# Involution with 64x64 diagonal pieces, and the third layer's grouped mix and routing in four token groups

## The edit

In the involution each diagonal matrix is a 128x64 buffer: its upper 64 partitions hold a 64x64 diagonal, and so do its lower 64. A tap becomes two matmuls of 64 rows by 64 columns over 256 pixels. Even taps multiply straight (partitions 0 to 63 into output partitions 0 to 63, 64 to 127 into 64 to 127) into one PSUM bank, odd taps crosswise into another, so that the four matmuls of a pair of taps use the four quarters of the array. The crosswise sum has its halves swapped; ScalarE copies it out (`second`), and when the sum is turned into rows a second matmul with a swapped identity adds it. TensorE takes 30 of the 49 taps, VectorE 19, and 12 diagonal buffers stand in place of 4. The rows of the second pair of images are turned and added one turn later.

The weights of the grouped mix are computed in the second layer's expert stage, after its routing (`GroupedWeights`). The results of the second layer's experts are not added at the end of that stage: the third layer's expert stage loads them back itself, and in four groups of eight blocks adds them, normalises, mixes, adds the mix, normalises again, and routes. ScalarE writes the normalised rows of the mix. The two stages in between are gone. In the third layer the exponential of the two best logits is computed once for all tokens after the routing.

```diff
-    PE_TAPS = 24
+    PE_TAPS = 30
     N = 4
-    with stage(nc, core, "inv", "cleared", "staged", "diag", "diag_used", "v_done", "sum_done", "turned", "added") as (s, buf):
+    Q = P // 2
+    with stage(nc, core, "inv", "cleared", "made", "staged", "diag", "pair_used", "second_sb", "v_done", "sum_done", "turned",
+               "added") as (s, buf):
         pad = [buf(f"pad{u}", [C, PADSIDE, PADSIDE]) for u in range(N)]
         tap = [buf(f"tap{u}", [C, KK]) for u in range(N)]
         acc = [buf(f"acc{u}", [C, SIDE, SIDE]) for u in range(N)]
-        DIAGS = 4
-        diag = [buf(f"diag{u}", [C, C]) for u in range(DIAGS)]
+        second = [buf(f"second{u}", [C, HW]) for u in range(N)]
+        DIAGS = 12
+        diag = [buf(f"diag{u}", [C, Q]) for u in range(DIAGS)]
+        ones_at, swapped = buf("ones_at", [C, Q]), buf("swapped", [C, C])
         img = core.xn_cm[:, :].rearrange("c (b n) -> c b n", b=B)
-        n_dve = KK - PE_TAPS
-        turn_diags, turn_steps = N * PE_TAPS, N * n_dve
+        n_dve, pairs = KK - PE_TAPS, PE_TAPS // 2
+        turn_diags, turn_pairs, turn_steps = N * PE_TAPS, N * pairs, N * n_dve
         square = "p (y x) -> p y x"
 
         def window(u, k):
             return pad[u][:, k // K:k // K + SIDE, k % K:k % K + SIDE]
 
-        def prod(u):
-            return core.ps[:, u * BANK:u * BANK + HW]
+        def prod(u, way):
+            at = (N + u % 2 if way else u) * BANK
+            return core.ps[:, at:at + HW]
 
         def rows(u):
-            return core.ps[:, (N + u) * BANK:(N + u) * BANK + HW]
+            at = 6 * BANK + u * HW
+            return core.ps[:, at:at + HW]
...
-                    for k in range(PE_TAPS):
+                def diagonals(i, u, some):
+                    for k in some:
                         n = u * PE_TAPS + k
-                        if i is not first or n >= DIAGS:
-                            act.wait_ge(s["diag_used"], i * turn_diags + n - DIAGS + 1)
-                        act.activation(diag[n % DIAGS][:, :], core.ident[:, :], ACT.Copy, scale=tap[u][:, k:k + 1])\
+                        if (i is not first or n >= DIAGS) and k % 2 == 0:
+                            act.wait_ge(s["pair_used"], i * turn_pairs + (n - DIAGS) // 2 + 1)
+                        act.activation(diag[n % DIAGS][:, :], ones_at[:, :], ACT.Copy, scale=tap[u][:, k:k + 1])\
                             .then_inc(s["diag"], 1)
 
+                def take_second(i, u, later):
+                    act.wait_ge(s["pair_used"], i * turn_pairs + (u + 1) * pairs)
+                    if later:
+                        act.wait_ge(s["turned"], i * N - N + u + 1)
+                    act.activation(second[u][:, :], prod(u, 1), ACT.Copy).then_inc(s["second_sb"], 1)
+
+                def turn(i):
+                    for u in range(N):
+                        act.wait_ge(s["staged"], i * N + u + 1)
+                        diagonals(i, u, range(0, DIAGS))
+                        if u:
+                            take_second(i, u - 1, i is not first)
+                        elif i is not first:
+                            take_second(i - 1, N - 1, False)
+                        diagonals(i, u, range(DIAGS, PE_TAPS))
+
                 first = 0
-                for u in range(N):
-                    diagonals(first, u)
+                act.wait_ge(s["made"], 6)
+                turn(first)
                 with act.Fori(1, B // N) as i:
-                    for u in range(N):
-                        diagonals(i, u)
+                    turn(i)
+                take_second(B // N - 1, N - 1, False)
 
             @block.tensor
             def _(pe):
                 def products(i, u):
                     if i is not first:
                         pe.wait_ge(s["sum_done"], i * N - N + u + 1)
-                    for k in range(PE_TAPS):
-                        n = u * PE_TAPS + k
-                        pe.wait_ge(s["diag"], i * turn_diags + n + 1)
-                        pe.matmul(prod(u).rearrange(square, y=SIDE), diag[n % DIAGS][:, :], window(u, k),
-                                  start=k == 0, stop=k == PE_TAPS - 1).then_inc(s["diag_used"], 1)
+                    if i is not first or u >= 2:
+                        pe.wait_ge(s["second_sb"], i * N + u - 1)
+                    for m in range(pairs):
+                        wait_turn(pe, s["diag"], i * turn_diags + u * PE_TAPS + 2 * m + 2, core.passed)
+                        for way in range(2):
+                            k = 2 * m + way
+                            d = diag[(u * PE_TAPS + k) % DIAGS]
+                            for q in range(2):
+                                r, o = q * Q, (q ^ way) * Q
+                                last = pe.matmul(prod(u, way)[o:o + Q, :].rearrange(square, y=SIDE), d[r:r + Q, :],
+                                                 window(u, k)[r:r + Q], start=m == 0, stop=m == pairs - 1)
+                        last.then_inc(s["pair_used"], 1)
 
                 def turn_sum(i, u):
+                    pe.wait_ge(s["second_sb"], i * N + u + 1)
                     pe.wait_ge(s["sum_done"], i * N + u + 1)
-                    if i is not first:
-                        pe.wait_ge(s["added"], i * N - N + u + 1)
+                    if i is not first and u % 2 == 0:
+                        pe.wait_ge(s["added"], i * N + u + 2)
                     flat = acc[u][:, :, :].rearrange("c y x -> c (y x)")
                     for h in range(2):
-                        last = pe.transpose(rows(u)[:, h * P:(h + 1) * P], flat[:, h * P:(h + 1) * P], core.ident[:, :])
+                        at = slice(h * P, (h + 1) * P)
+                        pe.matmul(rows(u)[:, at], flat[:, at], core.ident[:, :], start=True, stop=False)
+                        last = pe.matmul(rows(u)[:, at], second[u][:, at], swapped[:, :], start=False, stop=True)
                     last.then_inc(s["turned"], 1)
 
                 def turn(i):
                     products(i, 0)
+                    if i is not first:
+                        turn_sum(i - 1, 2)
+                        turn_sum(i - 1, 3)
                     products(i, 1)
                     products(i, 2)
                     turn_sum(i, 0)
                     turn_sum(i, 1)
                     products(i, 3)
-                    turn_sum(i, 2)
-                    turn_sum(i, 3)
 
                 first = 0
                 turn(first)
                 with pe.Fori(1, B // N) as i:
                     turn(i)
+                turn_sum(B // N - 1, 2)
+                turn_sum(B // N - 1, 3)
...
-                        dve.tensor_tensor(acc[u][:, :, :], acc[u][:, :, :], prod(u).rearrange(square, y=SIDE), ALU.add)\
+                        dve.wait_ge(s["pair_used"], i * turn_pairs + (u + 1) * pairs)
+                        dve.tensor_tensor(acc[u][:, :, :], acc[u][:, :, :], prod(u, 0).rearrange(square, y=SIDE), ALU.add)\
                             .then_inc(s["sum_done"], 1)
 
                 def add_pair(i, pair):
+                    dve.wait_ge(s["turned"], i * N + 2 * pair + 2)
                     for u in (2 * pair, 2 * pair + 1):
-                        dve.wait_ge(s["turned"], i * N + u + 1)
                         out = core.x_rows[:, bass.ds(i * (N * HW) + u * HW, HW)]
                         dve.tensor_tensor(out, out, rows(u), ALU.add).then_inc(s["added"], 1)
 
-                with dve.Fori(0, B // N) as i:
+                dve.sem_inc(s["added"], N)
+                pair_taps(0, 0)
+                pair_taps(0, 1)
+                add_pair(0, 0)
+                with dve.Fori(1, B // N) as i:
                     pair_taps(i, 0)
+                    add_pair(i - 1, 1)
                     pair_taps(i, 1)
                     add_pair(i, 0)
-                    add_pair(i, 1)
+                add_pair(B // N - 1, 1)
...
+class GroupedWeights:
+
+    SIGNALS = ("mix_exped", "mix_shifted", "mix_hot", "mix_turned", "mix_hotT", "mix_mask", "mix_counted", "mix_weff", "mix_rank", "mix_rankT", "mix_rankT_sb", "mix_square", "mix_square_sb", "mix_perm", "mix_wfin", "mix_w_in")
+
...
+    def scalar(self, act):
+        act.wait_ge(self.s["mix_shifted"], 1)
+        act.activation(self.pr[:, :, :], self.lg[:, :, :], ACT.Exp).then_inc(self.s["mix_exped"], 1)
+        act.wait_ge(self.s["mix_square"], 1)
+        act.activation(self.twice[:, :], self.bank(5, C), ACT.Copy).then_inc(self.s["mix_square_sb"], 1)
+        act.wait_ge(self.s["mix_perm"], 1)
+        act.activation(self.core.wfin[:, :], self.bank(6, C), ACT.Copy, scale=self.gain[:, 0:1]).then_inc(self.s["mix_wfin"], 1)
+
+    def tensor(self, pe):
+        pe.wait_ge(self.s["mix_hot"], 1)
+        for q in range(2):
+            pe.transpose(self.bank(q, C, MIX_GROUPS), self.hot[:, q, :], self.core.ident[:, :]).then_inc(self.s["mix_turned"], 1)
+
...
+        pe.wait_ge(self.s["mix_square_sb"], 1)
+        pe.wait_ge(self.s["mix_weff"], 1)
```

(230 more changed lines are left out.)

238 lines of the change are left out of this document (108 added, 130 removed).

## The computation

```python
x = x + _L0_conv_ref(_ln_c(x), ...)          # involution: 49 taps per channel and image
    out = conv_general_dilated(x_r, wgt, window_strides=(1, 1), padding=[(3, 3), (3, 3)],
                               feature_group_count=b * c)      # 7x7, one filter per image and channel
...
t = t + _L1_ffn_ref(_ln_t(t), ...)           # 8 experts, top 2, capacity 640
x = x + _L2_conv_ref(_ln_c(x), L2_conv_conv, L2_conv_S, L2_conv_T)
    w_eff = conv * t_gain[:, None, None, None] * mask[:, :, None, None]
    dense = conv_general_dilated(x_scaled, w_eff, ...)         # 1x1
    p = jnp.argsort(t, stable=True)
    return dense[:, p[p]]
t = t + _L2_ffn_ref(_ln_t(t), ...)           # 8 experts, top 2
```

## Where the time went without the edit

| | us |
|---|---|
| time, median of 3 runs | 2252.32 (2250.95 to 2252.86) |
| the profiled execution's own time | 2252.44 |
| its span in the trace | 2250.7 |
| TensorE busy (matmuls) | 1500.4 (67%) |
| VectorE busy | 1366.6 (61%) |
| ScalarE busy | 863.9 (38%) |
| GpSimd busy | 874.7 (39%) |
| granted TensorE clock, mean of the span | 0.814 of full speed |

### One profiled run, no edit

One profiled execution on the slowest core, in us unless ns is written; L12 is line 12 of the kernel. 1 busy time (PEld: TensorE's weight loads), 2 busy tenths in 40 slices (PEclk: granted clock), 3 DMA queues, 4 the chain that ended last, 5 costly groups with the idle time before them and its releaser, 6 DMA issues. The chain is left out here.

```text
span 2250.7 us, 30593 instructions
## 1 busy us (share of the span) xinstructions
PE 1500.4 (67%) x7272; PEld 1094.0 (49%) x7273; DVE 1366.6 (61%) x2894; ACT 863.9 (38%) x1737; POOL 874.7 (39%) x759
## 2 busy tenths in 40 slices
PE   4499950898075677766766331944329945899993
PEld 2388840798032222222222331944329942799993
DVE  4399972232877999999998770347503358542334
ACT  2288830343055544454444020412103313554441
POOL 1000027455010556566665055530655520371552
PEclk7599955899585899999999655976559976899996
DMA  4600021221201000000000111232112230311224
GB/s 162 257 1 1 0 103 51 67 65 50 74 9 14 0 1 0 0 0 0 0 0 0 67 55 30 63 101 77 42 57 70 65 91 14 118 51 36 68 68 115
DMA packets 108444, 114.94 MB, mean 51 GB/s; under 512 B 17114, under 2 KB 93503, under 8 KB 107760
## 3 DMA queue, kind: packets, MB, share of 16 engines
q1 hardware_dynamic: 90960, 83.49, 12.3%
q0 software_dynamic: 17408, 30.60, 4.2%
HBM read 59.35 MB, written 59.11 MB: 53 GB/s over the span
## 5 line engine op out<-in xcount | busy, mean ns | idle before, releaser
L1443 POOL DMA_INDIRECT results<-ex_y,ex_x x288 | 291.6, 1013 | 323.0 <-DVE ex_y L1406 206.7
L850 POOL TENSOR_TENSOR xn_cm<-xn_cm,scan_c 128x1024 f32<-128x1024 f32 x128 | 301.0, 2352 | 196.0 <-DVE xn_cm L816 194.7
L754 PE MATMUL ps<-xn_cm,ident 128*128 128x512 f32 x448 | 245.8, 675 | 128.3 <-POOL xn_cm L850 101.4
L1436 POOL DMA_INDIRECT slots<-ex_row,ex_idx x256 | 253.1, 989 | 183.9 <-issue 126.9
L1236 ACT ACTIVATE ex_hid<-ps,ex_w_all 128x256 f32<-128x256 f32 x416 | 174.6, 471 | 340.9 <-PE ps L1136 340.0
L816 DVE TENSOR_TENSOR_SCAN xn_cm<-xn_tm,ps 128x1024 f32<-128x1024 f32 x128 | 292.6, 2286 | 5.8 <-ACT xn_tm L788 0.8
L1147 PEld LDWEIGHTS ps<-ex_w_all,ex_hid 128*128 128x128 f32 x2304 | 278.5, 192 | 6.5
L1147 PE MATMUL ps<-ex_w_all,ex_hid 128*128 x2304 | 280.5, 275 | 0.0
L1136 PE MATMUL ps<-ex_xT,ex_w 128*128 128x256 f32 x1152 | 277.4, 384 | 0.7 <-DVE ex_xT L1392 0.7
L1136 PEld LDWEIGHTS ps<-ex_xT,ex_w 128*128 128x128 f32 x1152 | 211.2, 193 | 24.4 <-DVE ex_xT L1392 1.0
L754 PEld LDWEIGHTS ps<-xn_cm,ident 128*128 128x128 f32 x448 | 82.2, 204 | 247.5 <-POOL xn_cm L850 146.5
(11 more groups left out here) (369 smaller groups left out, 1958.8 us busy)
## 6 DMA issues: line engine op xcount, KB each, us to landing
ex_x<-slots SPq DMA_DIRECT2D x152, 129.0 KB, 2.3
slots<-fill SPq DMA_DIRECT2D x18, 924.5 KB, 14.3
ex_row<-results SPq DMA_DIRECT2D x32, 512.0 KB, 7.1
ex_w_all<-in_L_experts SPq DMA_DIRECT2D x24, 578.0 KB, 8.3
results<-ex_y,ex_x POOLq DMA_INDIRECT x288, 2.3
results<-fill SPq DMA_DIRECT2D x4, 1024.0 KB, 26.1
slots<-ex_row,ex_idx POOLq DMA_INDIRECT x256, 2.4
ex_w_all<-in_L_experts SPq DMA_DIRECT2D x8, 512.0 KB, 7.4
```

The costliest lines, as they stand in the source:

```text
L754: last = pe.matmul(y_ps[h], core.ident[:, :], hc[n % 2][:, h, :], start=n == 0, stop=n == NS - 1)
L850: pool.tensor_tensor(hc[u], h_st[u], over(c_sb[u][:, :], 1, HALVES), ALU.mult).then_inc(s["hc"], 1)
L1436: pool.indirect_dma_start(core.slots, bass.IndirectOffsetOnAxis(ap=idx[:, k, j:j + 1], axis=0), row[k][:, j, :], None, bounds_check=ROWS - ...
L1443: pool.indirect_dma_start(core.results, bass.IndirectOffsetOnAxis(ap=xbuf[v][:, t, C:C + 1].bitcast(I32), axis=0), ybuf[v][:, t, :], None, ...
```

## On the chip

Faster: a run takes 2.8% less time than it did.

| | before | after |
|---|---|---|
| time, median | 2252.03 us | 2188.27 us (2188.16 to 2192.07) |
| ratio | | 0.9721, 95% interval 0.9704 to 0.9738 |
| span of the profiled execution | 2250.7 us | 2190.3 us |
| granted TensorE clock, mean | 0.814 | 0.815 |

A forecast was written before the change was run, and what follows sets the result against it. Bounds: the start of GpSimd's scatter train between the second and third layers' experts, and ScalarE in the involution. Gains 44 + 17 = 61 us give 2191 us, range 2168 to 2236; faster 0.94, same 0.03, slower 0.03.

The forecast's parts named there:

- 17 us from the involution: Involution stage: expected to end about 17 us sooner, with ScalarE the limit at about 160 us and 3 us more start and tail.
- 44 us from the front: Between second and third layers' experts: first scatter at 1540.5 us instead of 1584.8, a gain of 44 us.
- the front's limit: Third layer's experts: GpSimd's 64 scatters run back to back and the expert loop waits for the last; only their start counts.
- The mix weights also hid: Second layer's experts: computing the mix weights there was claimed to hide behind that layer's scatters.
- VectorE's part: Before the third layer's first scatter: adds 9 us, mix statistics 6.5, product adds 3, routing one group 14, waits 2.
- the price of the stage boundary: Entry to the third layer's expert stage: results' load starts about 5 us later, for a stage boundary and clearing more semaphores.
- the price of a diagonal: Involution, ScalarE: an estimated 0.32 us for each of 480 half-width diagonals, about 160 us with 16 evacuations.
- ScalarE as the limit of the involution: Involution: ScalarE, at about 160 us, becomes the limit if the four quarter matmuls of a pair overlap.
- own figure for VectorE: Involution: VectorE falls to 19/25 of its taps, some 142 us of the 178 us nearly full before.
- the four quarters overlap: Involution, TensorE: four quarter matmuls of a pair overlap; 240 pairs at 0.45 to 0.6 us, 110 to 145 us.
- strongest way to the other side: Involution: float32 passes issue in order, only two quarters overlap, 0.9 us a pair, 217 us; or the granted clock halves.
- worst case: Whole kernel: granted clock halves, costing 40 to 50 us in the involution, and the front gains less: 2258 us.

## Review

### Why the prediction came out near the measured time, and which of its steps missed

The main cause of the 63.8 us is the involution, about two thirds. Its 64x64 matmuls run in four quarters of the array at once, so a pair of taps takes TensorE 0.47 us where one tap took 0.453; with that TensorE takes 30 taps instead of 24 and VectorE 19 instead of 25. With the involution changed alone the kernel took 2211.7 us, ratio 0.9809, and its stage became 39.0 us shorter. The other third comes from what stands between the second and the third layer's experts (here called the front): the first of the third layer's scatters started 57.3 us after the second layer's last store instead of 92.4. With the front changed alone the kernel took 2229.8 us, ratio 0.9905. No run divides the front's gain between the mix weights computed earlier and the work in groups. In the kernel before, 13.6 us passed from the mix stage's first instruction to its first added product (1538.57 to 1552.18 us), most of them for the weights.

The prediction said 2191 us and the kernel took 2188.3. That the total came so close is luck: it summed 17 us from the involution and 44 us from the front, and the traces show 39.5 and 35.1, less 10.9 us of waits that it had not priced. These three make 63.7 us. The profiled execution lost 4 us more in an untouched stage, about what it took longer than the other three.

**Right: the front's limit.** The prediction held that GpSimd's train of 64 scatters, once started, sets the end, so that only the first scatter's start counts, and that later groups would come soon enough. The train lasted 83.3 us after the change and 81.4 before, and first and last scatter moved together, by 71.9 and 70.1 us. After its first scatter GpSimd waited only 0.6 us for indices. The mix weights also hid, as predicted: from the second layer's expert stage's start to its last store it took 209.8 us with them and 210.1 without. VectorE's part was also sized well: from the first weighted add to the first scatter it said 34.5 us (9, 6.5, 3, 14 and 2), and the trace shows 35.5 (1477.41 to 1512.90 us).

**Wrong: the price of the stage boundary.** The prediction let the loading of the results start 5 us later than before, for a stage switch and the clearing of more semaphores. It started 13.6 us later: 14.8 us behind the end of GpSimd's last store (1456.59 to 1471.39) instead of 1.2 (1493.42 to 1494.61). With the drain of GpSimd at the end of that expert stage left out, the idle time between its last store and the next stage fell from 10.86 to 1.80 us, the first scatter came 8.9 us sooner, and the kernel took 2181.6 us (6.7 us less by the medians, 10.8 by the ratios). The kernel before had the same drain at the end of that stage, but behind GpSimd's last store the stage still loaded and added the results for 24 us, and VectorE was idle for only 0.54 us at the boundary. That the drain ran in the shadow of this work is the reading that fits; no row shows the drain itself. The remaining 3.95 us from the stage's start to the load, in which a longer list of semaphores is cleared, are about the 5 us that the prediction allowed. The front thus brought 35.1 us instead of 44.

**Wrong: the price of a diagonal, and with it ScalarE as the limit of the involution.** The prediction gave one half-width diagonal 0.32 us, hence 160 us of ScalarE and a gain of 17 us. (From the 178 us that it names the sum gives 15; 17 needs the stage's 180 us, from 111 to 291.) It names no source for the 0.32 us; the only price of a diagonal among its rows is the duration of a full-width one, 402 ns. But a duration is not a step. Diagonals without a wait between them start every 0.239 us, though each lasts 335 ns. Written 128 columns wide they start every 0.292 us and last 390 ns, and the kernel took 2197.6 us, 8.6 us more by the ratios. The trace of the kernel before held this step already, in its first four diagonals, the only ones that waited for no buffer: 1.28 us for four, the last of them 0.40, which leaves 0.29 us from start to start.

```profile
110.78 1.28 ACT L460 ACTIVATE inv_diag<-ident,inv_tap 128x128 f32<-128x128 f32 x4 [2.81 <-POOL inv_tap L441]
112.49 0.40 ACT L460 ACTIVATE inv_diag<-ident,inv_tap 128x128 f32<-128x128 f32 x1 [0.43 <-PE ps L478]
```

So the overlap is worth 0.11 us of a diagonal and the narrow write 0.053 us, which is 0.84 ns a column. The Trainium skill, ScalarE: Activation LUTs, section Step-by-step: what each stage is for, gives 0.833 ns an element whatever the function. This case's 64 columns fewer agree with it (0.053 us).

480 x 0.239 us and 16 copies of 0.36 us make 120 us, below VectorE's 131, which are eight times the 16.3 us that two images take it (from 181.51 to 197.84 and to 214.15 us). The prediction's own figure for VectorE, 142 us, would have given nearly the whole gain. That VectorE is the limit now is read from the trace and not shown by a run that takes work from it. In the middle of the stage it works without a wait. TensorE, busy for 130 of the 140 us, shows no gap there either, but it needs only 15.6 us for two images (189.66 to 205.23 us) and is making up for a slow start, at a granted clock of 0.84 from 111 to 126 us and with gaps. That start cost VectorE 6.7 us of waiting for the first sums, and the last turned rows cost it 2.6 us more; with these the 131 us become the stage's 140.

**Right: the four quarters overlap.** The prediction let a pair of taps take 0.45 to 0.6 us, and it took 0.47. Its strongest way to the other side was that only two quarters would overlap, 0.9 us a pair. That did not happen, but its price for a pair was right: with odd taps multiplied in the same two quarters as the even ones a pair took 0.91 us, and TensorE was busy for 217.4 us in these matmuls. The 2258 us that the prediction gave for its worst case were too few for this one: the kernel took 2280.7 us in one run, slower than before the change, and the involution ended 54 us later than before (345.39 us instead of 291.36). The Trainium skill, TensorEngine Tiling (Array Packing), section Key Properties, says that different tiles can load weights and multiply in parallel. This case's trace agrees for the multiplications of four 64x64 tiles in float32 (0.47 us for the four, 0.91 us with two tiles).

**Not foreseen: two waits moved forward.** The change also placed VectorE's waits for the gate bias and for the shared expert's weights ahead of the statistics that do not need them, and the prediction says nothing of them. VectorE stood idle there for 3.6 us in the first layer and 7.3 us in the fourth. With the waits put back the kernel took 2179.3 us, 9.0 us less by the medians and 11.5 by the ratios, and the two stages reached their first scatter 10.5 us sooner in all.

**Not a loss of the change: the clock of a later stage.** In the profiled execution the gated low-rank stage, whose code is unchanged, lasted 37.2 us instead of 33.2, at a granted clock of 0.62 instead of 0.74. That execution is the slowest of the changed kernel's four by 3.7 us or more, and no other trace shows such a loss. The stage lasted 33.2 us at 0.72 with the involution changed alone, 33.9 us at 0.68 with the front changed alone, 33.8 us at 0.68 with the waits put back, and 33.4 us at 0.74 without the drain. So some tenths of a microsecond may come with the new front, and the rest is one execution's. What moves the clock there stays open.

### What to carry to other kernels

Take the step between instructions, not the duration of one, as the price of a stream on one engine: look for a place where several of them run without a wait, as the first four diagonals of the kernel before did, and divide. When work is moved from the end of a stage into the next one, ask what ran in its shadow: here the 9 us drain of GpSimd cost nothing until the 24 us of loading and adding left. And read a change for moved waits as well as for moved work: two lines put a few instructions too early cost 11 us of a gain that would have been 75. Before a few microseconds of one trace are laid to a change, see whether the profiled execution is a typical one and whether other traces show the same.

### What the runs showed of the hardware that was not expected

The drain of GpSimd after indirect stores whose landing had been waited for took 9.1 us (10.86 less 1.80 us of idle time). Four 64x64 float32 matmuls over 256 columns in four different quarters took 0.47 us together, nearly the same as one 128x128 matmul of the same columns (0.453 us), though each is recorded as two passes; in only two quarters they took 0.91 us. The two straight quarters write different partitions of one PSUM bank, and so do the two crosswise ones, and this did not keep them apart: with only the straight quarters in use the matmul records start in twos, 8 ns apart or less, and a tap took 0.453 us. ScalarE's copies of 128x64 float32 with a scale from SBUF last 335 ns each and start every 0.239 us where no wait stands between them.
